# The gated feed-forward stage of a Perceiver-style layer, run on from the wide projections without a barrier

**Profiler page.** How to read it: one execution, slowest core, us unless ns; L and a number is a source line. 1 busy time by engine, 2 the same in 40 slices (tenths; PEclk the granted TensorE clock), 3 DMA queues, 4 the chain that set the end, 5 groups by cost and what they waited for, 6 DMA issues and landing times. The chain is left out here.

```text
span 3636.7 us, 77830 instructions
## 1 busy us (share of the span) xinstructions
PE 3483.4 (96%) x31956; PEld 2685.8 (74%) x31956; DVE 1790.2 (49%) x3434; ACT 1107.3 (30%) x1264; POOL 2034.2 (56%) x1174
## 2 busy tenths in 40 slices
PE   7999999999999999999999999969998899869999
PEld 5777777777777777777777777757776788758887
DVE  5323233233233332332333323377887766679997
ACT  2233333333333333333333333341112322221111
POOL 2276876877878768768686787514444300023332
PEclk9999999999999999999999999999999999989999
DMA  3211011110110111101101011020113322130000
GB/s 122 71 39 45 25 45 33 36 33 27 44 43 25 45 33 36 37 24 52 35 28 42 33 36 45 4 103 33 55 46 120 122 80 79 56 108 24 17 23 18
DMA packets 83512, 174.67 MB, mean 48 GB/s; under 512 B 7200, under 2 KB 43296, under 8 KB 74016
## 3 DMA queue, kind: packets, MB, share of 16 engines
q1 hardware_dynamic: 82656, 168.20, 13.5%
q10 hardware_dynamic: 576, 2.10, 0.2%
HBM read 136.46 MB, written 33.82 MB: 47 GB/s over the span
## 5 line engine op out<-in xcount | busy, mean ns | idle before, releaser
L1039 DVE TENSOR_REDUCE x_maxima<-a_bank 128x1 f32<-128x512 f32 x960 | 593.2, 682 | 1236.7 <-PE a_bank L1163 1236.7
L92 PE MATMUL a_bank<-x_wv,x_ctx 128*128 128x512 f32 x3072 | 744.6, 397 | 2.5 <-DVE x_maxima L1033 2.5
L92 PE MATMUL a_bank<-x_ctx,x_wk 128*128 128x512 f32 x3072 | 741.7, 396 | 1.3 <-POOL x_ctx L900 1.3
L813 POOL TENSOR_TENSOR x_pairs<-x_probsT 128x1024 f32<-128x1024 f32 x240 | 572.2, 2384 | 238.8 <-ACT x_probsT L968 234.4
L92 PEld LDWEIGHTS a_bank<-x_wv,x_ctx 128*128 128x128 f32 x3072 | 564.4, 188 | 172.8 <-DVE x_maxima L1039 42.2
L92 PEld LDWEIGHTS a_bank<-x_ctx,x_wk 128*128 128x128 f32 x3072 | 564.8, 188 | 142.4 <-issue 19.3
L968 ACT ACTIVATE x_probsT<-a_bank 128x2048 f32<-128x2048 f32 x256 | 481.7, 1882 | 362.3 <-PE a_bank L1177 297.9
L962 ACT ACTIVATE x_v<-a_bank 128x512 f32<-128x512 f32 x256 | 153.0, 598 | 608.3 <-PE a_bank L92 608.3
L958 ACT ACTIVATE x_k<-a_bank,x_bk 128x512 f32<-128x512 f32 x256 | 176.2, 688 | 505.9 <-PE a_bank L92 505.9
L900 POOL TENSOR_TENSOR x_ctx<-x_ctx_raw,x_ctx 128x2048 fp32r<-128x2048 f32 x64 | 296.0, 4626 | 5.0
L1163 PE MATMUL a_bank<-x_k,x_q_max 32*128 32x512 f32 x2048 | 283.5, 633 | 12.8 <-ACT x_k L958 12.8
(11 more groups left out here) (201 smaller groups left out, 3884.0 us busy)
## 6 DMA issues: line engine op xcount, KB each, us to landing
x_ctx_raw<-in_ctx SPq DMA_DIRECT2D x64, 1024.0 KB, 4.9
m_ff_src<-in_w_ff SPq DMA_DIRECT2D x44, 192.0 KB, 2.5
wq_ff<-m_ff_dst SPq DMA_DIRECT2D x44, 192.0 KB, 1.9
m_w_raw<-in_w SPq DMA_DIRECT2D x32, 256.0 KB, 2.9
q_x<-in_x SPq DMA_DIRECT2D x16, 256.0 KB, 4.1
q_all<-q_out SPq DMA_DIRECT2D x16, 256.0 KB, 2.2
x_q_max<-q_all SPq DMA_DIRECT2D x16, 256.0 KB, 6.5
x_q<-q_all SPq DMA_DIRECT2D x16, 256.0 KB, 2.7
```

The costliest lines, as they stand in the source:

```text
L92: mm = pe.matmul(out, lhs[a], rhs[b], start=first and n == 0, stop=last and n == 2)
L813: eng.tensor_tensor(pairs[:], probsT[:, s % 2, :, 0:2], probsT[:, s % 2, :, 2:4], ALU.add).then_inc(paired, 1)
L1039: dve.tensor_reduce(maxima[:, c, g * HG + j:g * HG + j + 1], banks[:, j], AX.X, ALU.max).then_inc(maxed, 1)
```

**Starting point.**

| | before |
|---|---|
| time, median of 3 runs | 3635.07 us |
| profiled execution: its time, its span | 3638.49 us, 3636.7 us |
| TensorE products busy over the span | 3483.4 us (96%) |
| VectorE, ScalarE, GpSimd busy | 1790.2, 1107.3, 2034.2 us |
| granted TensorE clock, mean of the span | 0.988 |
| last product of the wide projections ends | 3172.26 us |
| first turning of a feed-forward weight starts | 3186.08 us |
| first gate product starts | 3224.90 us |

**Computes.**

```python
def _layernorm(x, axis=-1, eps=1e-05):
    m = jnp.mean(x, axis=axis, keepdims=True)
    v = jnp.var(x, axis=axis, keepdims=True)
    return (x - m) / jnp.sqrt(v + eps)

def fp4_quant_dequant(x):          # blocks of 16 along the last dim
    xb = x.reshape(shape[:-1] + (shape[-1] // BLOCK, BLOCK))
    scale = jnp.maximum(jnp.max(jnp.abs(xb), axis=-1, keepdims=True) / 6.0, jnp.float32(1e-12))
    xn = xb / scale
    idx = jnp.searchsorted(_MID, jnp.abs(xn))
    return (_GRID[idx] * jnp.sign(xn) * scale).reshape(shape)

def fp4_linear(x, w):
    return jnp.einsum('bsk,nk->bsn', fp4_quant_dequant(x), fp4_quant_dequant(w))

x = x + cross_attention(_layernorm(x), ctx_1024)                 # 16 x 128 x 512, 2048 keys
x = x + self_attention_block(_layernorm(x), ...)                 # its last part: gelu(y @ w1 + b1) @ w2 + b2
z = _layernorm(x)
x = x + fp4_linear(silu(fp4_linear(z, w_gate)) * fp4_linear(z, w_up), w_down)   # 512 -> 1408 -> 512
```

**Patch.**

`ffn_phase` becomes `ffn_stage`, a further stage of the first block, in SBUF places, PSUM banks and (in part) semaphores of earlier stages. The weights are rounded in 11, 13, 13 and 7 pieces over the four groups. In the last group each of the steps 1 to 12 turns one or two of the 22 gate and up pieces between TensorE's output products and the next hidden products, through two PSUM banks; input tile 0 is normalised, rounded and turned in steps 12 to 15. The 12 down pieces are turned in the first feed-forward step, between the gate and up products of tile 0 (`second(s)`), also through two banks.

```diff
 QPIECES = WCOLS // QW
-QPER = QPIECES // (B // MT)
+QPER = 13
...
+    FIRST_FF, LAST_FF = QPER - 2, QPIECES - 3 * QPER + 2
+    ff_v, ffq_v = ((a[0:FIRST_FF], a[FIRST_FF:FIRST_FF + 2 * QPER].rearrange("(m q) p n -> m q p n", q=QPER),
+                    a[FIRST_FF + 2 * QPER:]) for a in (w_ff, wq_ff))
...
+                if last and f % 2 == 1 and f // 2 + 2 < LAST_FF:
+                    load_ff(sp, m, f // 2 + 2, last=True)
...
+                if last and f % 2 == 1 and f // 2 < LAST_FF:
+                    store_ff(sp, m, f // 2, last=True)
+                if last:
+                    stage.after.sync_step(sp, f)
...
         sp.dma_start(x2_v[NM - 1], out_t[:]).then_inc(stored, 16)
-        sp.wait_ge(stored, START + 16 * NM)
-        for k in range(2):
-            sp.wait_ge(ff_stored[k], START + 16 * NM * ((QPER + 1 - k) // 2))
...
                 gelu(act, m, f)
                 if first and f + AHEAD - 1 < FT:
                     weights_hi(act, f + AHEAD - 1)
+                if last:
+                    stage.after.scalar_step(act, f)
...
+                if last and f % 2 == 0 and f // 2 < LAST_FF:
+                    quantise_piece(dve, m, f // 2)
+                if last:
+                    stage.after.vector_step(dve, f)
...
                 output(pe, m, f - 1, first)
+                if last:
+                    stage.after.tensor_step(pe, f)
...
+def ffn_stage(nc, sc, banks, before, q, x2, wq_ff, out, id_t):
...
+    bank = [banks[:, k] for k in (1, 4, 7, 0, 2, 3, 6, 5)]
+    w_bank, d_bank = [banks[:, 0], banks[:, 7]], [banks[:, 2], banks[:, 3]]
...
+    pieces = [(k, c0 + i * P, [a[n][j][:, :, i * P:(i + 1) * P] for j in range(2)])
+              for n, (c0, m) in enumerate(CHUNKS) for k, a in enumerate((g_t, u_t)) for i in range(m // P)]
+    d_pieces = [(r, c // P, m // P) for r in (1, 0, 3, 2) for c, m in CHUNKS]
+    steps = {f: range(2 * f - 2, 2 * f) for f in range(1, 10)}
+    steps.update({10: (18,), 11: (19, 20), 12: (21,)})
+    WP, DP = len(pieces), len(d_pieces)
...
+    def load_weights(sp, n):
+        if n == 0:
+            sp.wait_ge(before.turned, START + B)
+            for k in range(2):
+                sp.wait_ge(before.ff_stored[k], START + 16 * before.ff_stores(NQ - 1, k))
+        if n >= 4:
+            sp.wait_ge(w_turned, C0 + n - 3)
+        k, t, dst = pieces[n]
+        first = (k * FF + t) * D
+        sp.dma_start(w_in[n % 4][:], w_flat[first:first + P * D].rearrange("(p n) -> p n", n=D))\
+            .then_inc(w_loaded[n % 4], 16)
+    def load_down(sp, r):
+        if r < 2:
+            for k in range(2):
+                sp.wait_ge(before.ff_stored[k], START + 16 * before.ff_stores(NQ, k))
+        else:
+            sp.wait_ge(w_turned, C0 + WP + (3 if r == 3 else 6))
+        first = 2 * FF * D + r * P * FF
+        sp.dma_start(d_in[r % 2][:], w_flat[first:first + P * FF].rearrange("(p n) -> p n", n=FF))\
+            .then_inc(w_loaded[r % 2], 16)
...
+    def load_first_x(sp, k):
+        sp.wait_ge(w_turned, C0 + min(19 + k, WP))
+        if k == 0:
+            sp.wait_ge(before.stored, START + 16)
+        load_x(sp, Tile(0, k))
+    def sync_step(sp, f):
+        if f == 0:
+            for n in range(4):
+                load_weights(sp, n)
+        for n in steps.get(f, ()):
+            if n + 4 < WP:
+                load_weights(sp, n + 4)
+        if f in (11, 12):
+            load_first_x(sp, f - 11)
+        if f == 13:
+            load_first_x(sp, 2)
+            load_first_x(sp, 3)
+        if f == FT - 1:
+            sp.wait_ge(before.gelu_done, START + NQ * FT)
+            sp.wait_ge(before.rb_ready, START + B)
+            load_down(sp, 1)
+            sp.wait_ge(before.acc_done, START + B)
+            load_down(sp, 0)
...
+        load_down(sp, 3)
+        load_down(sp, 2)
+        sp.wait_ge(before.stored, START + 16 * NQ)
+        pipeline(nc, sp, step, 3)
...
+        for k in range(2):
+            pool.wait_ge(before.ff_stored[k], START + 16 * before.ff_stores(NQ, k))
+        pool.memset(half[:], -0.5).then_inc(set_up, 1)
+        pool.wait_ge(set_up, C0 + 1)
+        pipeline(nc, pool, step, 2)
...
+    def weights_hi(act, n):
+        act.wait_ge(w_turned, C0 + n + 1)
+        act.activation(pieces[n][2][0], w_bank[n % 2].rearrange("p (c n) -> p c n", c=DC), ACT.Copy).then_inc(w_hi, 1)
...
+    def scalar_step(act, f):
+        for n in steps.get(f, ()):
+            weights_hi(act, n)
+        if f == FT - 1:
+            input_hi(act, Tile(0, 0), w_bank[0])
...
+                if second(s):
+                    if g == 0:
+                        act.wait_ge(before.out_ready, START + B)
+                    for n in range(4 * g, 4 * g + 4):
...
+    def vector_step(dve, f):
+        for n in steps.get(f, ()):
+            weights_lo(dve, n)
+        if f == 12:
+            input_stats(dve, Tile(0, 0))
+        if f == 13:
+            input_scales(dve, Tile(0, 0))
+        if f == 14:
+            input_grid(dve, Tile(0, 0))
+        if f == FT - 1:
+            input_lo(dve, Tile(0, 0), w_bank[0])
...
+            if s.exists():
+                input_stats(dve, s)
+                input_scales(dve, s)
...
+                if e1.exists():
+                    b = (3 * e1.k + g) % 2
+                    dve.wait_ge(up, START + e1.count(3, g + 1))
+                    dve.wait_ge(silu, START + e1.count(3, g + 1))
+                    dve.tensor_tensor(h[:, cols], bank[2 + b][:, 0:m], sg[:, b, 0:m], ALU.mult).then_inc(h_ready, 1)
+                if second(s):
+                    for n in range(4 * g, 4 * g + 4):
+                        down_lo(dve, n)
...
+                if e1.exists():
+                    dve.wait_ge(h_ready, START + e1.count(3, g + 1))
+                    await_count(dve, hq_ready, e1.count(3, g - 2))
+                    block_scales(dve, h[:, cols], h_scales(g), m, h_chain, START + e1.count(12, 4 * g))
+                if g == 0 and s.exists():
+                    input_grid(dve, s)
+                if g > 0 and e1.exists():
+                    round_hidden(e1, g - 1)
+            if s.exists():
+                input_lo(dve, s, bank[6])
+            if e1.exists():
+                round_hidden(e1, 2)
...
+    def turn_weights(pe, n):
+        pe.wait_ge(w_loaded[n % 4], loads_until(n))
+        await_from(pe, w_lo, W0, n - 1)
+        for c in range(DC):
+            mm = pe.transpose(w_bank[n % 2][:, c * P:(c + 1) * P], w_in[n % 4][:, c * P:(c + 1) * P], id_t[:])
+        mm.then_inc(w_turned, 1)
+    def turn_down(pe, n):
+        r, c, count = d_pieces[n]
+        pe.wait_ge(w_loaded[r % 2], d_loads_until(r))
+        pe.wait_ge(w_lo, W0 + WP + max(n - 1, 0))
+        for i in range(count):
+            mm = pe.transpose(d_bank[n % 2][:, i * P:(i + 1) * P], d_in[r % 2][:, (c + i) * P:(c + i + 1) * P], id_t[:])
+        mm.then_inc(w_turned, 1)
...
+    def tensor_step(pe, f):
+        for n in steps.get(f, ()):
+            turn_weights(pe, n)
+        if f == FT - 1:
+            pe.wait_ge(w_lo, W0 + WP)
+            turn_input(pe, Tile(0, 0), w_bank[0])
...
+                    for w, o, done in ((g_t[g], b, gate), (u_t[g], 2 + b, up)):
+                        for c in range(DC):
+                            mm = split_matmul(pe, bank[o][:, 0:m], [a[:, c * P:(c + 1) * P] for a in xT],
+                                              [a[:, c] for a in w], c == 0, c == DC - 1)
+                        mm.then_inc(done, 1)
+                        if second(s) and done is up:
+                            if g == 0:
+                                pe.wait_ge(before.out_ready, START + B)
+                            turn_down(pe, 4 * g)
+                            turn_down(pe, 4 * g + 1)
+                        elif second(s) and g > 0:
+                            turn_down(pe, 4 * g - 2)
+                            turn_down(pe, 4 * g - 1)
...
+            if second(s):
+                turn_down(pe, DP - 2)
+                turn_down(pe, DP - 1)
+            if s.exists():
+                turn_input(pe, s, bank[6])
+            if second(s):
+                pe.wait_ge(w_lo, W0 + WP + DP)
...
+        pipeline(nc, pe, step, 2, first=1)
...
-    wq_ff = nc.dram_tensor("wq_ff", [P, WCOLS], F32, kind="Internal").ap()
+    wq_ff = nc.dram_tensor("wq_ff", [QPIECES, P, QW], F32, kind="Internal").ap()
...
-    ffn_phase(nc, x2, wq_ff, a["ident"], out)
```

More of the change, by code:

```diff
@@ L246, in q_stage @@
     q.load_x, q.load_weights, q.store, q.await_stored = load_x, load_weights, store, await_stored
-    q.w_loaded, q.w_ready = w_loaded, w_ready
+    q.w_loaded, q.w_ready, q.w_hi, q.b_loaded, q.bias_ready = w_loaded, w_ready, w_hi, b_loaded, bias_ready
+    q.x_loaded, q.chain, q.var_ready, q.rstd_ready, q.y_ready = x_loaded, chain, var_ready, rstd_ready, y_ready
+    q.turned, q.yT_hi, q.projected, q.q_ready, q.stored = turned, yT_hi, projected, q_ready, stored
+    q.half_set = half_set
```

(89 more changed lines are left out.)

441 lines of the change are left out of this document (205 added, 236 removed).

**Forecast.** TensorE was taken to set the time around the stage border: 77.4 us there would become 44 us, saving 33.4 us, plus 1.4 us of recovered clock, 35 us together: 3600 us, from 3590 to 3612.

**Effect.** Run time went down by 1.1%.

The changed kernel takes 3597.09 us, the median of 4 runs (3595.48 to 3598.29); the kernel before 3635.30 us, the median of its 4 runs (3634.82 to 3638.85). The ratio is 0.9893, with a 95% interval from 0.9875 to 0.9910: 38 us shorter. The profiled execution took 3595.48 us.

A forecast was written before the change was run, and what follows sets the result against it.

The forecast's parts named there:

- The last group grows by 11.7 us: Last group of the wide projections: 22 x 4 turnings add 9.7 us, the first four loads queueing behind its transfers 2 us.
- The 2 us for the loads: Last group of the wide projections: the first four loads queue behind its own 1 MB transfers, adding 2 us.
- Nothing is exposed between the last projection product and the first gate product: Stage border, within the 77.4 us up to tile 1's first gate product: the barrier and exposed turning are taken out.
- The first feed-forward step is VectorE's and takes 32 us: First feed-forward step: VectorE sets it, about 16 us to chunk 1's hidden product, then 10.45 and 5.5 us; 32 us.
- The 2.6 us of output sums on VectorE: Start of the first feed-forward step: 2.63 us of VectorE's work, counted in the 16 us up to chunk 1's hidden product.
- Half of the 2.7 us of low clock behind the step comes back: Chunk after the first feed-forward step: low clock following idle time cost 2.7 us; about half returns, 1.4 us.
- Behind that point both kernels run alike: From input tile 1's first gate product on: TensorE is busy without a break in both kernels; no saving counted.
- The rival: Last group: waits on two banks and loads open gaps, TensorE's clock falls, adding 46 us: 3646 us; chance of slower 0.03.

**Why the prediction was right.**

The forecast was 3600 us, faster; measured were 3597.09 us and a ratio of 0.9893 (0.9875 to 0.9910).

The main cause of the gain is that the gate and up weights and the first input tile are turned inside the last group of the wide projections. With them turned behind that group, and everything else of the change kept but for four PSUM banks in place of two, the ratio was 0.9976 (0.9966 to 0.9986): 30 of the 38 us were gone. Outside the group loads, splitting and the chain of input tile 0 took 36.9 us, of which TensorE waited 21 us; inside it they made the group 11.0 us longer, by the turnings and one wait. The barrier is the smaller part: put back alone it cost 9.8 us between the last projection product and the first gate product of tile 1.

Point by point:

- The last group grows by 11.7 us, 9.7 for the turnings and 2 for the first loads. It grew by 11.0 us. At 0.79 us for eight, the 88 turnings come to 8.7 us, an estimate. The 2 us for the loads stood without a row behind them; the wait for the first load was 3.09 us and took some clock with it (0.82), but the kernel before already had a wait of 2.1 us in this group, for a hidden half.
- Nothing is exposed between the last projection product and the first gate product. The first gate product started right behind it, where 52.6 us had lain.
- The first feed-forward step is VectorE's and takes 32 us, 16 of them up to the hidden product of chunk 1. It took 32.75 us, 15.7 of them up to there. The number held; the mechanism held for the second half of the step and not for the first. In the first 10.1 us the chain that ended last runs over TensorE's products, the turning of down pieces and ScalarE's copy, so that the 15.7 us are met partly by luck. The 2.6 us of output sums on VectorE, a term of the 16 us, cost nothing there: with them done VectorE still waited 0.33 us for the products of chunk 0. With the border put back alone they ran in the pause ahead of the step, and the step took 34.31 us, not less, its first products at the low rate. From there on VectorE's work sets it: with the 12 subtractions for the down weights taken off VectorE, 7.3 us, the step took 23.99 us, though that also shortened the way of a piece through its bank.
- Half of the 2.7 us of low clock behind the step comes back, 1.4 us. This term was wrong: none did. The first 24 products of tile 1 took 8.34 us, as long as before (8.28), since two waits of 4.10 and 5.01 us lay ahead of them and the granted clock was 0.60. In the kernel with less work on VectorE, where the waits in the step were 0.61, 0.35 and 2.12 us, the first 12 of these products took 4.34 us, and in the changed kernel 5.26: there it came back in part.
- Behind that point both kernels run alike. This was wrong by 5.9 us, the largest miss of a term: TensorE is busy with hardly a break in both, but its 512-wide products follow one another at 227 to 230 ns instead of 233 to 235 ns, which makes a tile 0.46 us shorter, over some 15 tiles about 7 us, an estimate. Shifts of the tiles to the alignment of the changed kernel and the order of the PSUM banks were excluded as its cause, one after the other and together; a second block was too. The cause stays open.

The forecast sum was 33.4 + 1.4 = 35 us. The two profiles show 11.0 - 52.6 + 8.0, that is 33.6 us less up to the first gate product of tile 1, and 5.9 us behind it, 39.5 us together; by the medians the saving is 38.2 us. So the main mechanism, turning inside a busy group in place of an exposed stretch, and its size were right. The forecast missed by 3 us by the medians and by 4.7 us by the two profiles: the unforeseen spacing, less the clock that did not come back. That it came so close is in part luck, since these two misses go against each other; without the 5.9 us the time would have been about 3603 us.

The rival, that waits for banks and loads open gaps in every step of the last group and pull the clock down there, did not happen: from 8 us behind the first load on the group ran at a granted clock of 1.00, with eight turnings in 0.79 us between the products. There was room for it: VectorE was busy 52.7 of these 83 us and ScalarE 30.1. (The rival was priced on a group of 97 us; in the kernel before it measured 91.2.)

**What to carry to other kernels.**

Preparation for the next stage (loads, turning, splitting, the first tile's chain) is worth trying inside a stage that keeps TensorE busy and leaves time on the engines that split and on the transfer queue: here it cost 11.0 us there, most of it TensorE's own instructions, and 36.9 us behind the stage, where its whole chain of waits was exposed. What cannot go there and is put into the first step of the next stage must be summed up for the engine that sets that step. That engine can change within the step, here from TensorE to VectorE, so follow the chain and not one engine's durations. When a busy engine's later part is called unchanged, compare the spacing of its instructions and not only that it has no idle time.

**What was not expected of the hardware.**

At a granted clock of 1.00, products of 128 x 128 by 512 columns followed one another every 227 ns in the wide projections and, for gate and up, in the feed-forward stage after the change, and every 233 ns in the feed-forward stage before it (down: 230 and 235 ns); those of 384 columns took 2.19 us for 12 in both. The Trainium skill, "TensorE: Matmul & The Clock Gate", section "Back-to-back issue gap", gives about 216 ns for an isolated product of 512 columns and about 131 ns in a sustained stream of weight loads and products. The rows of neither kernel agree with one of the two, and the measurement decides.

Moving tiles from 32 bytes past a multiple of 64 to a multiple of 256, and weights from 128 bytes past a multiple of 256 to such a multiple, places worked out from the order of allocation, changed the spacing by no more than 0.01 us in 2.80 for 12 products, and the time not at all (0.9999, 0.9990 to 1.0009). The Trainium skill, "SBUF — State Buffer", section "Operand start alignment", says that its rule is about legality and not speed, and that its runs timed nothing; for TensorE's operands the runs here add that these shifts made no difference that could be measured.

A block border cost TensorE 8.2 us of idle time when no semaphores were set anew and its next product waited for no load; before the change, with both, it was 13.8 us. How the 5.6 us between them divide was not tried.
